# A decoder layer on one core: unread products in TensorE's early pauses, and the causal mask added by TensorE

### What is the reference?

```python
# attention: 16 heads of width 8, keys and values through a latent of width 32
q = rope(heads(xn @ W_q));  lat = layernorm(xn @ W_dkv) * gamma + beta
k = rope(heads(lat @ W_uk)); v = heads(lat @ W_uv)
scores = where(tril, q @ k.T / sqrt(8), -inf)
x = x + merge(softmax(scores) @ v) @ W_o
# cross-attention to 32 context rows, 8 heads of width 64
x = x + merge(softmax(q2 @ k2.T / 8) @ v2) @ Wo + bo
# gated FFN of width 352; all operands rounded blockwise to FP4
x = x + fp4_linear(silu(fp4_linear(xn, w_gate)) * fp4_linear(xn, w_up), w_down)
```

### What does the change do?

The steps get a new order: nearly every tick of `AT` is new. TensorE gets a new step "busy" with fifty ticks, 10 to 371 of some 1,540: each is a product of a 128x128 identity with the 512 columns of the causal mask, into a bank of PSUM that is free, and nobody reads it. GpSimd's `mask_probs` is gone; in its place TensorE adds the mask (-1e30 above the diagonal) to the scores in PSUM, by a product over all 128 rows for each diagonal tile and each of the two row halves, before the exponential. The values wait for the exponentials instead of the masks. Small steps of the preparation change engines (`var1` and `varl` from GpSimd to VectorE, the clearing of `va` from VectorE to GpSimd), and some preparation results go to other banks.

```diff
+    "busy": [10, 13, 14, 17, 19, 21, 23, 27, 29, 71, 73, 75, 131, 169, 172, 181, 183, 187, 195, 210, 212, 215, 228,
+        235, 240, 242, 261, 262, 265, 269, 271, 273, 278, 281, 284, 287, 293, 297, 307, 309, 320, 326, 336, 337, 362,
+        364, 366, 368, 369, 371],
...
-    "load_x": [9, 11, 38],
-    "load_ffn": [31],
-    "load_xattn": [5],
-    "load_out": [12],
+    "load_x": [5, 22, 56],
+    "load_ffn": [11],
+    "load_xattn": [6],
+    "load_out": [25],
...
-            def mask_probs(n, e):
-
-                done = SCORES_BEFORE[n] + (e + 1) * len(units_of(SLOT_AT[n][0]))
-                wait(pool, "probs_d", done)
-                if kind(SLOT_AT[n][0]) == 0:
-                    pair = probs[n % 2][:, 3072 * e:3072 * e + 3072]
-                    m = pair.rearrange("p (a c) -> p a c", a=6)[:, :, 0:P]
-                    g.affine_select(out=m, in_=m, compare_op=ALU.is_ge, fill=0.0, base=0,
-                                    pattern=[[0, 6], [1, P]], channel_multiplier=-1)
...
+            def keep_busy(name):
+
+                if reader[name]:
+                    wait(pe, *reader[name])
+                mm(bank[name], identb[:, :], causal[:, :], start=True, stop=True)
...
                     for r in range(2):
                         rows = slice(HALF * r, HALF * r + SPLIT + 2)
                         last = mm(stp[:, 512 * r + to:512 * r + to + width], ks[rows, c, j * P:(j + 1) * P],
-                                  qs[rows, c, q:q + width], start=True, stop=True)
+                                  qs[rows, c, q:q + width], start=True, stop=(q != j * P), skip_group_check=True)
+                    for r in range(2 if q == j * P else 0):
+                        last = mm(stp[:, 512 * r + to:512 * r + to + P], causal[:, S - P:S], identb[:, :],
+                                  start=False, stop=True, skip_group_check=True)
                 last.then_inc(s["st_mm"], 1)
...
                 if j == 0:
-                    pe.wait_ge(s["masked_d"], 2 * (n + 1))
+                    pe.wait_ge(s["probs_d"], SCORES_BEFORE[n + 1])
...
+                if step == "busy":
+                    keep_busy(IDLE_BANK[i])
```

More of the change, by code:

```diff
@@ L180 @@
[L180 to L201, removed]
@@ L202 @@
-    "exph": [725, 809, 987, 1032, 1264, 1303, 1397, 1476, 1511, 1517],
-    "magh": [735, 813, 989, 1038, 1269, 1306, 1402, 1479, 1514, 1519],
-    "sumh": [739, 819, 993, 1044, 1277, 1311, 1404, 1483, 1516, 1520],
-    "out": [805, 879, 1031, 1103, 1320, 1394, 1440, 1522, 1532, 1534],
-    "xnT_mm": [25, 72, 162, 237],
-    "lat_mm": [66, 156, 233, 449],
-    "latT_mm": [95, 202, 434, 736],
-    "rope_mm": [33, 105, 118, 210, 227, 441, 483, 756],
-    "v_mm": [195, 428, 723, 1046],
-    "set_mm": [17, 27, 36, 41, 50, 55, 60, 98, 109, 114, 176, 214, 217],
@@ L212 @@
-    "sel_mm": [69, 74, 76, 79, 81, 84, 85, 87, 88, 90, 91, 92, 124, 126, 128, 130, 132, 133, 134, 136, 138, 139, 140,
-        143],
-    "max_mm": [147, 149, 150, 152, 155, 159, 165, 167, 169, 172, 178, 180, 185, 187, 189, 192, 194, 199, 200, 205,
[8 rows of a table removed]
-    "nrows_mm": [223, 314, 421, 543, 712, 868, 1034, 1186],
-    "score": [242, 256, 264, 272, 282, 292, 300, 307, 313, 318, 322, 326, 330, 333, 336, 341, 350, 357, 365, 372, 379,
[8 rows of a table removed]
-    "turn": [353, 438, 596, 729, 928, 1002, 1176, 1382],
-    "attT_mm": [460, 505, 740, 835, 1013, 1019, 1195, 1209, 1392, 1393],
@@ L235 @@
-    "x1_mm": [473, 518, 774, 844, 1030, 1041, 1201, 1250, 1400, 1403],
-    "var2_mm": [531, 545, 807, 873, 1052, 1080, 1233, 1307, 1410, 1414],
-    "sim": [551, 564, 786, 860, 1061, 1089, 1222, 1274, 1415, 1420],
-    "xprobT_mm": [575, 606, 880, 905, 1117, 1151, 1285, 1342, 1439, 1444],
-    "x2_mm": [591, 617, 892, 918, 1130, 1180, 1325, 1352, 1446, 1451],
-    "dqxT_mm": [638, 695, 935, 977, 1204, 1247, 1357, 1395, 1477, 1486],
-    "gate": [648, 747, 945, 981, 1216, 1261, 1364, 1406, 1482, 1492],
@@ L242 @@
-    "up": [680, 766, 966, 997, 1238, 1278, 1379, 1427, 1495, 1502],
-    "dqhT_mm": [780, 856, 1009, 1068, 1296, 1329, 1423, 1497, 1525, 1528],
-    "down": [796, 874, 1022, 1095, 1313, 1385, 1432, 1504, 1529, 1531],
-}
+    "load_x": [5, 22, 56],
+    "load_ffn": [11],
+    "load_xattn": [6],
+    "load_out": [25],
+    "store_parts": [105, 155, 202, 246, 473, 550, 760, 882],
+    "stack_q": [128, 376, 457, 611, 739, 902, 1020],
+    "stack_k": [190, 373, 452, 608, 733, 912, 1015],
+    "place": [277, 363, 466, 604, 771, 910, 1077, 1216],
@@ new lines @@
+    "store": [843, 899, 1041, 1097, 1344, 1392, 1519, 1530, 1541, 1544],
+    "rstd1": [53, 87, 157],
+    "xc": [44, 79, 146],
+    "rstdl": [72, 115, 173, 509],
+    "rope_sum": [166, 211, 292, 512, 582, 829],
+    "rest": [184, 222, 303, 527, 593, 844],
+    "low": [197, 239, 317, 542, 606, 874],
+    "w_norm": [59],
+    "w_round": [121],
+    "w_dq": [134],
+    "va_zero": [34],
+    "zero_kx": [24],
+    "outw": [98],
+    "sq2": [520, 573, 792, 837, 1067, 1107, 1237, 1241, 1398, 1405],
+    "rstd2": [548, 602, 880, 886, 1091, 1132, 1258, 1264, 1416, 1424],
@@ new lines @@
+    "xprob": [578, 617, 896, 907, 1120, 1152, 1270, 1279, 1430, 1438],
[4 rows of a table added]
+    "normx": [627, 674, 926, 964, 1174, 1227, 1355, 1378, 1456, 1471],
+    "roundx": [641, 704, 942, 976, 1219, 1244, 1372, 1393, 1468, 1482],
+    "dqx": [647, 709, 946, 979, 1224, 1247, 1375, 1402, 1472, 1484],
+    "normh": [732, 809, 996, 1025, 1288, 1328, 1448, 1459, 1511, 1524],
+    "roundh": [776, 854, 1012, 1039, 1305, 1342, 1494, 1500, 1527, 1533],
+    "backh": [726, 801, 994, 1024, 1284, 1325, 1443, 1446, 1514, 1520],
@@ new lines @@
+    "dqh": [783, 864, 1017, 1047, 1311, 1348, 1497, 1506, 1532, 1536],
+    "xn": [26, 63, 95, 168],
+    "xnT": [37, 74, 135, 237],
+    "latn": [80, 120, 188, 519],
+    "latT": [90, 152, 477, 759],
+    "swap": [60, 114, 145, 182, 274, 502, 530, 818],
+    "high": [77, 126, 175, 219, 300, 522, 589, 838],
+    "mid": [93, 142, 193, 232, 312, 536, 601, 850],
+    "va": [130, 470, 754, 1045],
+    "stack_a": [110, 117, 161, 164],
+    "set_evac": [31, 42, 45, 54, 66, 69, 122, 205, 227, 250, 254, 256, 259],
@@ new lines @@
+    "exp": [295, 306, 316, 325, 333, 342, 347, 352, 358, 365, 370, 374, 378, 381, 385, 390, 398, 406, 412, 423, 430,
[4 rows of a table added]
+    "nrows": [272, 360, 464, 598, 767, 906, 1075, 1212],
+    "oT": [386, 467, 628, 749, 943, 1031, 1186, 1358],
+    "attT": [484, 492, 769, 778, 1048, 1054, 1214, 1226, 1388, 1389],
+    "x1cT": [513, 570, 786, 830, 1064, 1103, 1221, 1232, 1395, 1400],
+    "xexp": [563, 607, 887, 890, 1098, 1138, 1262, 1267, 1420, 1427],
+    "xprobT": [591, 630, 909, 920, 1142, 1175, 1289, 1295, 1435, 1449],
@@ new lines @@
+    "dqxT": [658, 719, 958, 990, 1234, 1293, 1401, 1409, 1477, 1492],
+    "tanh": [672, 736, 969, 1000, 1251, 1306, 1412, 1418, 1486, 1496],
+    "dqhT": [802, 881, 1028, 1061, 1329, 1369, 1504, 1516, 1535, 1540],
+    "stats1": [30, 57, 132],
+    "mv1": [38, 76, 144],
+    "var1": [50, 83, 147],
+    "statsl": [61, 97, 154, 491],
+    "mvl": [64, 104, 165, 503],
+    "varl": [68, 112, 170, 506],
+    "cos": [55, 107, 141, 174, 267, 499, 523, 812],
+    "sin": [65, 119, 159, 206, 288, 507, 577, 825],
@@ new lines @@
+    "rope_sum0": [70, 123],
+    "rest0": [89, 138],
+    "low0": [99, 149],
+    "va_ones": [46],
+    "wdkv_sum": [35],
+    "wdkv_mean": [40],
+    "wdkv_c": [47],
+    "w_sorted": [36],
+    "select": [20],
+    "stack_d": [125, 129, 167, 171],
+    "outw_sum": [78],
+    "outw_mean": [96],
+    "w_max": [41],
+    "w_scale": [48],
+    "w_recip": [51],
+    "w_exp": [85],
+    "w_mag": [92],
+    "w_sum": [113],
+    "max": [180, 185, 189, 192, 196, 200, 201, 208, 213, 216, 220, 221, 223, 229, 233, 236, 241, 245, 247, 252, 255,
[8 rows of a table added]
@@ new lines @@
+    "nhigh": [263, 353, 460, 592, 756, 893, 1065, 1204],
+    "nlow": [266, 355, 461, 594, 758, 897, 1069, 1206],
+    "rsum": [415, 472, 638, 757, 965, 1040, 1203, 1373],
+    "att": [419, 476, 640, 762, 968, 1042, 1205, 1376],
+    "var2": [545, 600, 862, 871, 1089, 1130, 1256, 1261, 1414, 1422],
+    "xmax": [555, 580, 795, 842, 1076, 1113, 1242, 1250, 1404, 1410],
+    "xsh": [560, 584, 799, 847, 1080, 1122, 1245, 1253, 1408, 1415],
+    "xden": [567, 612, 891, 898, 1104, 1145, 1266, 1272, 1425, 1432],
@@ new lines @@
+    "xrden": [576, 615, 894, 904, 1117, 1150, 1268, 1276, 1428, 1436],
+    "x2c": [610, 643, 914, 933, 1155, 1207, 1347, 1362, 1447, 1458],
+    "sum3": [616, 663, 921, 945, 1176, 1218, 1361, 1371, 1457, 1485],
+    "maxx": [619, 661, 916, 940, 1161, 1213, 1349, 1366, 1450, 1461],
+    "scalex": [622, 665, 919, 953, 1166, 1220, 1351, 1370, 1451, 1463],
+    "recipx": [624, 667, 923, 959, 1171, 1222, 1353, 1374, 1454, 1469],
+    "expx": [632, 691, 929, 966, 1183, 1231, 1359, 1380, 1460, 1473],
@@ new lines @@
+    "magx": [635, 697, 930, 970, 1209, 1236, 1364, 1381, 1462, 1475],
```

(106 more changed lines are left out.)

### What does the profiler show before the change?

The page is one execution under the profiler, slowest core; times in us unless marked ns, Lnnn a source line. Parts: engine busy times, 40 slices in busy tenths (PEclk is TensorE's granted clock), DMA queues, the critical chain, the costliest instruction groups (busy, mean ns, idle before and its releaser), DMA issues.

```text
span 349.8 us, 6340 instructions
## 1 busy us (share of the span) xinstructions
PE 285.5 (82%) x1930; PEld 145.4 (42%) x1930; DVE 254.2 (73%) x895; ACT 175.3 (50%) x307; POOL 192.1 (55%) x278
## 2 busy tenths in 40 slices
PE   0676988998978898978989988888799889798454
PEld 0552424533212353535345455345554534546234
DVE  7796548879207769659998967769988748658762
ACT  5473343267545358865638647632443356633111
POOL 9989422047221207945816964844643537976742
PEclk9998565565558899999999999999989879999865
DMA  7604042002040420240150070040000000000000
GB/s 213 165 4 137 0 136 90 3 3 89 4 90 1 94 89 3 92 94 0 43 142 2 19 180 16 3 93 0 18 18 2 2 0 2 16 2 16 9 1 23
DMA packets 19905, 16.71 MB, mean 48 GB/s; under 512 B 1728, under 2 KB 19296, under 8 KB 19872
## 3 DMA queue, kind: packets, MB, share of 16 engines
q1 hardware_dynamic: 19488, 15.78, 16.9%
q10 hardware_dynamic: 384, 0.52, 0.5%
HBM read 8.83 MB, written 7.34 MB: 46 GB/s over the span
## 4 chain that ended last, share of the span: by engine, by line
PE 42%; issue 15%; DVE 15%; POOL 10%; ACT 8%; DMA 5%; SPq 4%; POOLq 0%; DVEq 0%; ACTq 0%
PE pvp L1468 7%; PE mxp L1432 6%; PE stp L1448 5%; DVE summed L1113 4%; ACT probs L899 4%; DMA ks<-parts_dram 3%; PE fnp L1551 3%; PE frp L1342 2%; PE fnp L1557 2%; POOL space L777 2%; SPq L539 1%; POOL rstdl L652 1%; DVE rmax L1113 1%; PE fnp L1347 1%; PE frp L1537 1%
## 5 line engine op out<-in xcount | busy, mean ns | idle before, releaser
L1113 DVE CUSTOM_DVE_ANT_0 summed<-mxp,causal 128x384 bf16<-128x384 f32 (+3 forms) x244 | 106.3, 482 | 31.4 <-PE mxp L1432 29.0
L899 ACT ACTIVATE probs<-stp 128x1024 f32<-128x1024 f32 (+2 forms) x96 | 84.6, 881 | 52.0 <-PE stp L1448 50.9
L1432 PE MATMUL mxp<-ks,qs 48*128 48x384 bf16 (+3 forms) x244 | 57.6, 329 | 12.9 <-DVE rmax L1113 8.0
L1468 PE MATMUL pvp<-probs,va 128*32 128x256 f32 (+3 forms) x576 | 53.0, 466 | 1.4 <-POOL probs L692 1.1
L1448 PE MATMUL stp<-qs,ks 50*128 50x256 bf16 (+3 forms) x288 | 39.9, 310 | 9.4 <-ACT probs L899 8.3
L689 POOL TENSOR_SCALAR_AFFINE_SELECT probs<-probs 128x768 f32<-128x768 f32 x24 | 20.8, 865 | 47.7 <-ACT probs L899 47.7
L1432 PEld LDWEIGHTS mxp<-ks,qs 48*128 48x128 bf16 x244 | 17.3, 98 | 46.4 <-DVE rmax L1113 32.4
L1448 PEld LDWEIGHTS stp<-qs,ks 50*128 50x128 bf16 x288 | 12.7, 96 | 40.4 <-ACT probs L899 28.7
L1468 PEld LDWEIGHTS pvp<-probs,va 128*32 128x32 f32 x576 | 14.8, 115 | 19.5 <-issue 14.7
L501 POOL TENSOR_TENSOR turned<-turned 128x512 f32<-128x512 f32 x6 | 7.6, 1268 | 24.9 <-DVE turned L1021 24.9
L1113 DVE DVE_READ_ACCUMULATOR2_ANT rmax<- 128x1 f32 x256 | 21.1, 83 | 0.0
(11 more groups left out here) (264 smaller groups left out, 607.4 us busy)
## 6 DMA issues: line engine op xcount, KB each, us to landing
parts_dram<-parts SPq DMA_DIRECT2D x8, 384.0 KB, 2.6
qs<-parts_dram SPq DMA_DIRECT2D x14, 192.0 KB, 3.4
ks<-parts_dram SPq DMA_DIRECT2D x14, 192.0 KB, 4.5
parts_dram<-parts SPq DMA_DIRECT2D x8, 256.0 KB, 2.9
xc<-in_x SPq DMA_DIRECT2D x4, 256.0 KB, 3.9
parts_dram<-parts SPq DMA_DIRECT2D x8, 128.0 KB, 2.7
out<-outr SPq DMA_DIRECT2D x6, 128.0 KB, 1.8
cos<-in_rope_cos ACTq DMA_DIRECT2D x1, 256.0 KB, 2.9
```

The lines of the kernel that those rows point to most:

```text
L899: nc.scalar.activation(probs[n % 2][:, at:at + 2 * pitch].rearrange("p (h q) -> p h q", h=2) [:, :, off:off + w], stp[:, :].rearrange("p ( ...
L1113: last = v.tensor_tensor_reduce(out=summed[:, r, e * w:(e + 1) * w], in0=max_bank(m, u)[:, e * w:(e + 1) * w], in1=causal[:, S - w:S], sca ...
L1432: last = mm(m0[:, e * w:(e + 1) * w], qs[rows, c, i * P:(i + 1) * P], ks[rows, c, 0:w], start=True, stop=True)
L1468: last = mm(pvp[32 * i:32 * i + 32, to:to + width], va[:, j, head + i, :], probs[n % 2][:, at:at + width], start=(sub == 0 and j == 0), st ...
```

### How fast was the old version?

| | |
|---|---|
| median of 3 runs | 357.29 us (351.46, 357.29, 358.16) |
| profiled execution | 351.54 us, span 349.8 us |
| mean granted TensorE clock | 0.858 |
| TensorE busy | 285.5 us, 82%, 1930 products |
| VectorE busy | 254.2 us, 73% |
| GpSimd busy | 192.1 us, 55%, of it 31.3 us of masks (20.8 + 10.5) |
| ScalarE busy | 175.3 us, 50% |
| the chain that ended last | TensorE 42%, issue 15%, VectorE 15%, GpSimd 10%, ScalarE 8%, transfers 5% |

### Faster or slower?

Slower: a run takes 7.6% more time than it did.

The changed kernel took 377.25 us (median of 4 runs, 374.89 to 377.55), the kernel before 355.94 us in the runs beside it: a ratio of 1.0761, with a 95% interval of 1.0701 to 1.0822. That is some 21 us slower, where 347 us had been forecast. Executions of one kernel spread with the clock that they were granted: the kernel before took from 342.3 us at a mean granted clock of 0.887 to 363.4 us at 0.825.

A forecast was written before the change was run, and what follows sets the result against it. TensorE was taken as the bound, at half clock in the first third and setting the pace later; 357 - 11 (clock) + 9 (mask) - 3 (GpSimd) - 5 (order) gave about 347 us, range 332 to 361.

The forecast's parts named there:

- the mask term: Diagonal tiles on TensorE: 256 more products at 80 ns, 20 us, about half where TensorE ends the wait: plus 9 us.
- the nearest row: The 128-column score product on TensorE, 11.0 us for 80; at 137 ns each it gave an upper bound of 35 us.
- a rival at 367 us: TensorE's clock stays at half despite unread products, mask products cost their whole 20 us and more; slower had chance 0.17.
- their clock: First third: unread products fill early pauses and may hold TensorE's clock up, shrinking the slow stretch; 11 us counted off.
- GpSimd's relief: 31 us of GpSimd masking goes, TensorE waited 1.1 us for it; GpSimd's later steps come earlier by perhaps 3 us.
- its gain: In the start, the new order with earlier loads removes much of a weight wait; 5 us counted off.
- the wait for the weight: A 9.3 us wait in the start, much of it to be removed by the new order's earlier loads.

### Why was the prediction wrong?

**The main cause is the 256 mask products over the full height of the array.** In the old order and without unread products they alone took the kernel from 355.5 to 376.4 us, a ratio of 1.061, out of the 1.076 of the whole change. With products of 64 rows in their places, as many and as wide, the kernel took 353.7 us, and with no masks at all 355.5 us. With full-height products of zeros it took 373.0 and 376.2 us in the two executions at a like clock, and 392 to 394 us in two at a lower one. So it is neither their number nor their values but their height. That their places matter too, between score products that take 50 rows in each half of the array, is argued: no run moves them.

**What a full-height product does there.** The two score products of a pair lie in the two halves and start 3 to 6 ns apart. In the unit read from the traces, products that keep to the halves followed pair after pair 0.06 us apart. The full-height pair started 0.16 us after a pair of 128-column score products, its own two products 0.07 us apart, and the next product 0.22 us after its start. That is 0.38 us instead of 0.12 for this diagonal tile. Over all pairs at the full clock the mean from score pair to next product is 0.47 us with the full height and 0.25 us with the half, and an estimate of 0.22 us for each of 128 pairs is some 28 us; 21 to 23 us of it showed in the medians. The page "TensorEngine Tiling (Array Packing)" of the Trainium skill, section Key Properties, says that changing the tiling mode, not just the tile, drains TensorE. The trace agrees in that the delay stands where the height changes, before the pair and behind it, and the weight load of the full-height products is idle for 17.9 us in 66 places, that of the half-height ones for 0.2 us; no row names a drain.

**What each part cost at an equal clock.** Medians of four hide a few microseconds, since executions differ in their granted clock. Span times (1 - mean granted clock) is a measure of the time lost to the lower clock. Over the 21 executions of the kernel before that ran beside the experiments, the time follows a line: 311.4 us plus 0.82 us for each microsecond lost, with a scatter of 1.2 us. How far other kernels lie off this line, on the mean of four executions, is an estimate of what they cost at an equal clock:

| kernel | us off the line | mean us lost to the clock |
|---|---|---|
| kernel before | 0 | 52.7 |
| old order, no mask on any engine | -3.0 | 59.2 |
| old order, products of 64 rows, zeros | +2.7 | 47.8 |
| old order, full-height mask products | +22.9 | 52.3 |
| old order, full-height products of zeros | +23.2 | 60.4 |
| new order, GpSimd's masks, no unread products | +1.8 | 67.8 |
| new order, GpSimd's masks, unread products | +10.5 | 59.3 |
| new order, unread products, no mask | +1.5 | 45.9 |
| new order, mask products, no unread products | +14.3 | 67.8 |
| the whole change | +25.3 | 48.9 |
| the whole change with a tile of zeros | +23.6 | 50.2 |

By these differences the mask products cost 22 to 26 us in either order, the unread products 9 to 11 us of their own work, and 256 products of 64 rows 6 us. The removal of GpSimd's masks gives 3 us, the new order by itself some 4 to 7. In the prediction's terms that is about +24 for the mask, -3 for GpSimd, -5 for the order, +10 for the unread products' work and -3 for the clock: some +23 us, where 21 were measured and -10 forecast.

**The step that failed first: the mask term was halved where it should have been taken whole.** The prediction counted 256 products at 80 ns, 20 us, and let only half of it, 9 us, lie where TensorE ends the wait. Measured were 20.9 us in the old order, by the table 26 us if the removal of GpSimd's masks is counted apart. Nothing in the rows supported the halving: the engine that got the work had the largest share of the chain (42%) and was busy 182 of 208 us in the middle stretch already. The exponentials' wait for the scores rose from 50.9 to 79.8 us with the mask products alone in the old order. That the unhalved 20 us came so close is in part luck: the 80 ns were a guess below the 137 ns of the nearest row, and the delay at a change of height was not in the working. The prediction had the whole 20 us in a rival at 367 us, above the top of its range and still 10 us below the 377.25 measured.

**The second: the unread products' own work was put at nothing, and their clock was booked whole.** The prediction took 11 us off for a stretch from 35 to 105 us whose clock they were to hold up. They filled the pauses before 35 us (14.33 us busy of 17, before 12.17), and the clock kept 1.00 until 44.5 us instead of 32.0. Then it fell all the same: the changed kernel's stretches from 35 us on show 0.64 and 0.68, against 0.55 and 0.57 before.

```profile
18.00:35.00 17.00, 14.33 (x90) 7.98 (x88) 15.46 (x36) 12.27 (x33) 14.53 (x10) 1.00 0.24 71
35.00:70.00 35.00, 33.95 (x154) 12.96 (x153) 21.40 (x92) 13.65 (x31) 12.70 (x12) 0.64 0.24 79
70.00:105.00 35.00, 32.32 (x186) 9.85 (x185) 14.24 (x63) 14.28 (x18) 3.57 (x3) 0.68 0.12 23
```

In the start TensorE was busy 93.0 us instead of 81.6, and the start was no shorter (107.0 us, before 106.0). One profile of a start proves little: the old order with mask products and no unread ones had 0.80 in its start, above the 0.78 of the changed kernel. Over all executions the effect is plain: left out of the changed kernel, the unread products took its mean granted clock from 0.867 to 0.875 down to 0.808 to 0.833, and the time from 377.3 to 380.7 us (measured at different times). By the table the clock gives 15 us of this and their work takes 11. And against the kernel before the changed one loses only 4 us less to the clock, since the new order without them loses 15 us more.

**GpSimd's relief was small, as counted.** Minus 3 us was counted. With GpSimd's masks left out and nothing put in their place the kernel took 355.5 us, with them 353.7 us; beside the clock this is the gain of some 3 us in the table, near its scatter. TensorE had waited 1.1 us for them.

**The new order was not the cause, and its gain was about the size that was hoped for.** The changed kernel without any mask, order and unread products kept, took 349.6 us against 355.5 us for the old order without any mask. Minus 5 us was counted for the order; the wait for the weight that was 9.3 us before is a wait of 2.8 us after, and the table's 4 to 7 us agree. With GpSimd's masks put into the new order and no unread products the kernel took 368 us; most of that is the clock of those executions (0.804 to 0.831), beside which they lie only 1.8 us off the line.

**What stays open.** With a tile of zeros the changed kernel took 377.4 us with its mask products and 349.6 us without. By the table 22 us of these 28 are the products, no more than in the old order, and the rest is the clock, which already differed in the two profiles before the first mask product. Why one list of work is granted more clock in one execution than in another, and why the new order without unread products is granted less than the old one, no run isolates. Nor does a run part the delay at a change of height from the loss of working side by side.

### What carries over to other kernels?

Before work is moved to TensorE, look at the rows that its products take beside those of their neighbours. Products that keep to the neighbours' half of the array cost little here (no loss in the median, an estimate of 6 us for 256 at an equal clock); the same products over all 128 rows, put between pairs that share the array, cost 21 us in the median and an estimate of 26 us. The half-height products masked nothing: a sum over all 128 rows of the mask would take two of them for each, and no run shows that. Where the receiving engine is the one that the others wait for, count its new work whole, and count the work of products that are there only for the clock. And before a difference of a few microseconds is read from medians, set each execution beside its granted clock.

### What did the runs show of the hardware?

- A product's duration in the trace does not tell its price: half-height and full-height products have medians of 218 and 229 ns, yet pairs of them followed one another after 0.06 and 0.22 us.
- 256 more products with 64 rows and 128 columns did not show in the median: 353.7 us with them, 355.5 us without any mask. At an equal clock they cost an estimate of 6 us, those with 128 rows 26 us.
- Two products that keep to different halves of the array start almost together (13 ns apart, median of 98 pairs); two full-height products of 128 columns start 66 ns apart (101 pairs).
- A microsecond lost to the lower clock (span times 1 less the mean granted clock) cost 0.82 us of time over 21 executions of the kernel before.
- The granted clock fell to 0.50 in the changed kernel at 44.5 us. Before it fell TensorE had been busy 5.00 and 3.95 of 5 us, and after it TensorE was shown busy without a pause. From 40 us on:

```profile
40.00:45.00 5.00, 3.95 (x28) 1.32 (x26) 5.00 (x16) 4.12 (x12) 3.78 (x4) 0.95 0.31 79
45.00:50.00 5.00, 5.00 (x14) 1.43 (x10) 2.07 (x8) 1.02 (x2) 3.24 (x3) 0.50 0.48 159
50.00:55.00 5.00, 5.00 (x28) 1.89 (x28) 1.94 (x7) 0.90 (x2) 0.26 (x1) 0.50 0.01 1
```

In the kernel without mask products, whose list of TensorE's work up to there has the same order, the clock was low earlier (0.63 to 0.71 from 30 to 45 us) and 1.00 from 45 to 70 us:

```profile
30.00:35.00 5.00, 3.65 (x16) 2.72 (x15) 4.97 (x7) 1.62 (x4) 2.72 (x2) 0.71 0.02 5
35.00:40.00 5.00, 5.00 (x21) 3.00 (x21) 3.42 (x15) 2.63 (x5) 3.10 (x5) 0.63 0.29 98
40.00:45.00 5.00, 5.00 (x16) 1.70 (x14) 3.12 (x10) 3.34 (x8) 3.89 (x4) 0.68 0.49 138
45.00:50.00 5.00, 4.77 (x31) 1.85 (x29) 5.00 (x16) 2.45 (x8) 2.14 (x3) 1.00 0.14 48
50.00:55.00 5.00, 4.84 (x37) 2.07 (x37) 3.68 (x17) 1.53 (x3) 2.45 (x3) 1.00 0.33 113
```

Each is one execution, so the two only show that the clock here is not set by the list of products alone.
